# Softmax sums over transposes, rows on ScalarE, one-hots in one instruction, and maxima products spread over the score tiles

### What does this kernel compute?

```python
x = x + xattn(layernorm(x), ctx, ...)
x = x + ffn(layernorm(x), ...)

def xattn(queries, keys, values):          # heads of 16 columns
    q, k, v = (queries @ Wq + bq), (keys @ Wk + bk), (values @ Wv + bv)
    weights = softmax(einsum('bhld,bhsd->bhls', q, k) * SCALE)
    return einsum('bhls,bhsd->bhld', weights, v) @ Wo + bo

def ffn(x):                                # K = 2 of E = 8 experts
    probs = softmax(xf @ Wg)
    topv, topi = top_k(probs, K)
    gates = topv / sum(topv)
    pos = cumsum(one_hot(topi)) at the chosen expert, minus 1
    dest = where(pos < cap, topi * cap + pos, dropped)
    buf[dest] = xf
    h = gelu(einsum('ecd,edh->ech', buf, W1) + b1)
    y = einsum('ech,ehd->ecd', h, W2) + b2
    return sum over K of y[dest] * gate
```

### What was edited?

The softmax sums, which a product with ones has left in dt (32 rows per group of heads, each sum repeated 8 times), are no longer inverted where they lie: TensorE transposes dt so that tokens lie on partitions, VectorE inverts 64 numbers per partition, ScalarE copies each one 16 times, and TensorE transposes the result back, in place of a product with a selection matrix. The first normalization's rows move from VectorE to ScalarE (scale and bias, the bias from GpSimd). The eight coarse one-hots become one instruction, and the token's weight moves from them to the fine ones; for the last chunk five of the eight fine ones are made by VectorE. The 16 maxima products, which stood in pairs, stand one on each side of the value product of tiles 3 to 10. Statistics, rows and maxima are put in another order on VectorE, the table product moves from tile 8 to tile 10, its addition behind the choice of experts, and the filler products of the last step are fewer.

```diff
-T_Q, T_NEGMAX = 1, 8
-T_MAX = (3, 3, 4, 4, 5, 6, 7, 7)
+T_Q, T_NEGMAX = 1, 11
+T_MAX = (3, 4, 5, 6, 7, 8, 9, 10)
-T_TABLE = 8
+T_TABLE = 10
+T_XN = 10
+LAST_LO = 3
...
         def pe_table(pe, j):
             pe.wait_ge(cs["tables_clear"], 2)
-            pe.wait_ge(s["hi_hot"], after(TOPK * SUB * j))
-            pe.wait_ge(s["lo_hot"], after(TOPK * SUB * j))
+            pe.wait_ge(s["hi_hot"], after(j))
+            if j == NCH:
+                pe.wait_ge(s["lo_half"], TOPK * SUB - LAST_LO)
+                pe.wait_ge(s["lo_hot"], TOPK * SUB * (j - 1) + LAST_LO)
+            else:
+                pe.wait_ge(s["lo_hot"], after(TOPK * SUB * j))
...
+        def pe_sums(pe, j):
+            pe.wait_ge(s["dt_ready"], after(NG * (j + 1)))
+            pe.wait_ge(s["over"], after(j))
+            for i in range(SUB):
+                mm = pe.transpose(banks[0][:, P * i:P * i + P], dt[:, P * i:P * i + P], ident)
+            mm.then_inc(s["dtt_psum"], 1)
...
                 if a_on and t in T_MAX:
-                    pe_maxima(pe, a, ba, T_MAX.index(t))
+                    pe_maximum(pe, a, ba, 2 * T_MAX.index(t))
                 if b_on and t >= 2:
                     pe_values(pe, k, n, t - 2, not f_on)
+                if a_on and t in T_MAX:
+                    pe_maximum(pe, a, ba, 2 * T_MAX.index(t) + 1)
...
                         mm.then_inc(s["q_psum"], 1)
+                        if f_on and m == 0:
+                            pe_sums(pe, j)
+                if f_on and not a_on and t == T_Q:
+                    pe_sums(pe, j)
                 if f_on and t == T_SPREAD:
                     if not b_on:
-                        pe_busy(pe, 5)
-                    pe.wait_ge(s["rd_ready"], after(j + 1))
-                    pe.wait_ge(s["over"], after(j))
+                        pe_busy(pe, 4)
...
                     for m in range(2):
-                        pe.matmul(banks[m][:], cc[:, C_SEL + P * m:C_SEL + P * m + P], rd[:], start=True, stop=True)\
-                          .then_inc(s["rb_psum"], 1)
+                        pe.wait_ge(s["rde_ready"], after(2 * j + m + 1))
+                        for i in range(SUB):
+                            mm = pe.transpose(banks[m][:, P * i:P * i + P], rde[:, i, P * m:P * m + P], ident)
+                        mm.then_inc(s["rb_psum"], 1)
...
+            if b_on:
+                pe_values(pe, k, n, NT - 2, not f_on)
             if ln_on and not a_on:
                 pe.wait_ge(cs["ident"], 16)
...
             if b_on:
-                pe_values(pe, k, n, NT - 2, not f_on)
                 pe_values(pe, k, n, NT - 1, not f_on)
...
             steps(pe, pe_step)
-            pe_busy(pe, 5)
+            pe_busy(pe, 3)
             pe_table(pe, NCH)
...
+        def act_normalize(act, c):
+            act.wait_ge(s["xn_nb"], after(c + 1))
+            act.wait_ge(s["xt_psum"], after(KC * c))
+            for i in range(SUB):
+                act.activation(xn[:, i, :], xt[:, i, :], ACT.Identity, bias=nb[:, i:i + 1],
+                               scale=rs[:, i:i + 1]).then_inc(s["xn_ready"], 1)
...
+                if f_on and t == T_Q:
+                    act.wait_ge(s["rd_ready"], after(j + 1))
+                    act.wait_ge(s["rb_psum"], after(2 * j))
+                    for m in range(2):
+                        act.activation(rde[:, :, P * m:P * m + P].rearrange("p i (h w) -> p i h w", w=HD),
+                                       rd[:, :, 8 * m:8 * m + 8].rearrange("p i (h w) -> p i h w", w=1)
+                                       .to_broadcast([P, SUB, 8, HD]), ACT.Copy).then_inc(s["rde_ready"], 1)
...
+                if ln_on and t == T_XN:
+                    act_normalize(act, a + 1)
...
             if f_on:
-                dve.wait_ge(s["dt_ready"], after(NG * (j + 1)))
+                dve.wait_ge(s["dtt_psum"], after(j + 1))
...
-                dve.wait_ge(s["rb_psum"], after(2 * j))
-                dve.reciprocal(rd[:], dt[:]).then_inc(s["rd_ready"], 1)
-            if k == NCH:
-                ffn["low"](dve, 1)
+                dve.wait_ge(s["rde_ready"], after(2 * j))
+                dve.reciprocal(rd[:], banks[0][:].rearrange("p (i h r) -> p i h r", i=SUB, r=8)[:, :, :, 0])\
+                   .then_inc(s["rd_ready"], 1)
...
                     dve.tensor_tensor(ot[:, m, :], banks[m][:], ou[:, m, :], ALU.mult).then_inc(s["ot_ready"], 1)
+            if k == NCH:
+                ffn["low"](dve, 1)
             if a_on:
                 dve.wait_ge(s["negmax"], after(4 * a))
                 maxima(dve, a, 0)
-                maxima(dve, a, 1)
...
-            for pair in range(2, 4):
+            for pair in range(1, 3):
                 if a_on:
                     maxima(dve, a, pair)
                 if f_on:
-                    statistics(dve, x1, j, st2, "x2", range(2 * pair - 4, 2 * pair - 2))
+                    statistics(dve, x1, j, st2, "x2", range(2 * pair - 2, 2 * pair))
             if f_on:
                 aggregate(dve, j, st2, mv2, "x2")
             if a_on:
-                for pair in range(4, 8):
-                    maxima(dve, a, pair)
+                maxima(dve, a, 3)
+            if ln_on:
+                dve.wait_ge(s["x_loaded"], after(16 * (a + 2)))
+                statistics(dve, xt, a + 1, st, "xn", range(0, 2))
+            if a_on:
+                maxima(dve, a, 4)
+            if f_on:
+                dve.wait_ge(s["x2_rs"], after(j + 1))
...
+                for i in range(SUB):
+                    dve.tensor_scalar(row[:, v, i, 0:D], x1[:, i, :], mv2[:, i, 0:1], rs2[:, i:i + 1],
+                                      ALU.subtract, ALU.mult).then_inc(s["x2_ready"], 1)
+            if a_on:
+                maxima(dve, a, 5)
+            if ln_on:
+                statistics(dve, xt, a + 1, st, "xn", range(2, SUB))
+                aggregate(dve, a + 1, st, mv, "xn")
+            if a_on:
+                maxima(dve, a, 6)
+                maxima(dve, a, 7)
...
             if f_on:
-                add_table(dve, j)
                 if k == NCH:
                     ffn["low"](dve, 3)
                 choose(dve, j)
+                add_table(dve, j)
             if ln_on:
-                dve.wait_ge(s["xn_rs"], after(a + 2))
-                dve.wait_ge(s["xt_psum"], after(KC * (a + 1)))
-                for i in range(SUB):
-                    dve.tensor_scalar(xn[:, i, :], xt[:, i, :], mv[:, i, 0:1], rs[:, i:i + 1],
-                                      ALU.subtract, ALU.mult).then_inc(s["xn_ready"], 1)
...
-            for r in range(TOPK):
-                for i in range(SUB):
-                    dve.tensor_scalar(hi_hot[:, SUB * r + i, :], cc[:, C_HI:C_HI + NTILES],
-                                      hi[:, SUB * r + i:SUB * r + i + 1], cc[:, C_W + i % 2:C_W + i % 2 + 1],
-                                      ALU.is_equal, ALU.mult).then_inc(s["hi_hot"], 1)
+            dve.tensor_tensor(hi_hot[:], bcast(cc[:, C_HI:C_HI + NTILES].rearrange("p (a n) -> p a n", a=1),
+                                               [P, TOPK * SUB, NTILES]),
+                              bcast(hi[:].rearrange("p (c a) -> p c a", a=1), [P, TOPK * SUB, NTILES]),
+                              ALU.is_equal).then_inc(s["hi_hot"], 1)
+            dve.wait_ge(s["lo_ready"], after(j + 1))
+            for c in range(LAST_LO if j == NCH - 1 else TOPK * SUB, TOPK * SUB):
+                dve.tensor_scalar(lo_hot[:, c, :], cc[:, C_LO:C_LO + TT], lo[:, c:c + 1],
+                                  cc[:, C_W + c % 2:C_W + c % 2 + 1], ALU.is_equal, ALU.mult).then_inc(s["lo_half"], 1)
...
-                for c in range(TOPK * SUB):
-                    pool.tensor_scalar(lo_hot[:, c, :], cc[:, C_LO:C_LO + TT], lo[:, c:c + 1], None, ALU.is_equal)\
+                for c in range(TOPK * SUB if k < NCH else LAST_LO):
+                    pool.tensor_scalar(lo_hot[:, c, :], cc[:, C_LO:C_LO + TT], lo[:, c:c + 1],
+                                       cc[:, C_W + c % 2:C_W + c % 2 + 1], ALU.is_equal, ALU.mult)\
                         .then_inc(s["lo_hot"], 1)
...
+            if name == "xn":
+                pool.tensor_scalar(ng[:], moments[:, :, 0], -1.0, None, ALU.mult).then_inc(s["xn_ng"], 1)
+                pool.wait_ge(s["xn_rs"], after(c + 1))
+                pool.wait_ge(s["xn_ng"], after(c + 1))
+                pool.tensor_tensor(nb[:], ng[:], root[:], ALU.mult).then_inc(s["xn_nb"], 1)
```

More of the change, by code:

```diff
@@ L78 @@
 C_TRI = C_ID + P
-C_SEL = C_TRI + P
-C_BLK = C_SEL + 2 * P
+C_BLK = C_TRI + P
 C_ON = C_BLK + 8 * S
@@ L95, in constants @@
     c[:, C_TRI:C_TRI + P] = np.triu(np.ones((P, P)), 1)
[L96 to L99, removed]
     for h in range(8):
@@ L115, in constants @@
     return c
-COUNTS = """xn_stats xn_mv xn_ve xn_rs xn_ready xt_psum xt_ready q_psum q_hi q_lo max_psum max_read negmax
```

(48 more changed lines are left out.)

### What did one profiled run look like?

How to read it: one execution, slowest core, us unless ns; L and a number is a source line. 1 busy time by engine, 2 the same in 40 slices (tenths; PEclk the granted TensorE clock), 3 DMA queues, 4 the chain that set the end, 5 groups by cost and what they waited for, 6 DMA issues and landing times.

```text
span 773.6 us, 12224 instructions
## 1 busy us (share of the span) xinstructions
PE 717.9 (93%) x4223; PEld 581.8 (75%) x4223; DVE 452.2 (58%) x1157; ACT 348.9 (45%) x668; POOL 375.2 (48%) x365
## 2 busy tenths in 40 slices
PE   7786999999999988889999999999999999999993
PEld 3342555555565544549999999999999999999993
DVE  4783787888878757624735535447455365374431
ACT  2144344463544544115555455555455454555551
POOL 2430141323413054061766774757757668576643
PEclk9899999999999999789999999999999999999997
DMA  5676646737564553131342621512415325122222
GB/s 167 153 198 201 151 114 153 197 97 195 160 150 111 141 184 101 50 120 57 66 128 25 157 45 26 156 16 45 138 26 146 60 24 167 30 40 40 44 28 25
DMA packets 55910, 79.93 MB, mean 103 GB/s; under 512 B 20875, under 2 KB 45509, under 8 KB 53681
## 3 DMA queue, kind: packets, MB, share of 16 engines
q1 hardware_dynamic: 40057, 59.79, 26.8%
q0 software_dynamic: 14784, 17.47, 13.7%
q10 hardware_dynamic: 1008, 1.90, 1.0%
HBM read 40.56 MB, written 20.05 MB: 78 GB/s over the span
## 4 chain that ended last, share of the span: by engine, by line
PE 36%; POOL 12%; issue 8%; DVE 3%; ACT 1%; DMA 0%; POOLq 0%; DVEq 0%; ACTq 0%
PE bank L1136 18%; PE bank L1120 16%; POOL out L1286 5%; POOL xin L1261 4%; POOL b2g L1277 2%; DVE ys L1222 2%; PE bank L1104 1%; DVE hl L1232 0%; DMA xin<-rows,near 0%; PE bank L632 0%; POOL xr L999 0%; PE bank L565 0%; POOL xin L1295 0%; ACT hh L1177 0%; DVE hi_hot L953 0%
## 5 line engine op out<-in xcount | busy, mean ns | idle before, releaser
L1232 DVE TENSOR_TENSOR hl<-hf,hh 128x360 fp32r<-128x360 f32 x192 | 115.1, 605 | 193.1 <-ACT hf L1177 193.0
L1177 ACT ACTIVATE hh<-bank,b1s 128x360 fp32r<-128x360 f32 x192 | 107.8, 561 | 194.3 <-issue 102.1
L1286 POOL DMA_INDIRECT out<-ys,near x72 | 132.2, 1837 | 129.3 <-DVE ys L1222 114.6
L1136 PE MATMUL bank<-w2h,hh 128*120 128x256 f32 x576 | 162.5, 282 | 3.9 <-DVE ys L1222 3.5
L1136 PE MATMUL bank<-w2h,hl 128*120 128x256 f32 x576 | 161.9, 281 | 0.0
L1136 PE MATMUL bank<-w2l,hh 128*120 128x256 f32 x576 | 161.9, 281 | 0.0
L1136 PEld LDWEIGHTS bank<-w2h,hh 128*120 128x120 f32 x576 | 104.6, 182 | 6.5 <-issue 5.4
L1261 POOL DMA_INDIRECT xin<-rows,near x72 | 93.9, 1305 | 29.9 <-issue 22.9
L706 ACT ACTIVATE pr<-bank 102x512 f32<-102x512 f32 (+1 forms) x96 | 56.0, 593 | 113.7 <-PE bank L516 113.4
L1177 ACT ACTIVATE hf<-bank,b1s 128x360 f32<-128x360 f32 x192 | 106.3, 553 | 0.0
L1136 PEld LDWEIGHTS bank<-w2l,hh 128*120 128x120 f32 x576 | 104.7, 182 | 0.0
(11 more groups left out here) (132 smaller groups left out, 1011.2 us busy)
## 6 DMA issues: line engine op xcount, KB each, us to landing
qs<-qh SPq DMA_DIRECT2D x90, 128.0 KB
w1raw<-w SPq DMA_DIRECT2D x8, 1024.0 KB, 4.8
w2raw<-w SPq DMA_DIRECT2D x8, 1024.0 KB, 7.3
qs<-ql SPq DMA_DIRECT2D x45, 128.0 KB
rows<-row SPq DMA_DIRECT2D x8, 528.0 KB, 3.4
xt<-x SPq DMA_DIRECT2D x8, 512.0 KB, 6.3
xr<-x SPq DMA_DIRECT2D x8, 512.0 KB, 5.2
out<-x SPq DMA_DIRECT2D x8, 512.0 KB, 3.2
```

The lines of the kernel that those rows point to most:

```text
L1136: mm = pe.matmul(YB[t][0:TT, 0:D], h_[:, m % NH, TT * t:TT * t + TT], w_[eo][:, m, :], start=first, stop=final)
L1177: act.activation(h_[:, m % NH, 0:n], HB[at % 3][:, 0:n], ACT.Gelu_apprx_tanh, bias=b1s[:, e, m:m + 1]).then_inc(s[ready], 1)
L1232: dve.tensor_tensor(hl[:, m % NH, 0:n], hf[:, m % NH, 0:n], hh[:, m % NH, 0:n], ALU.subtract)\
L1286: pool.indirect_dma_start(out[:, :], bass.IndirectOffsetOnAxis(ap=near[eo][:, 3 * c + t:3 * c + t + 1].bitcast(U32), axis=0), ys[0:TT, y0, ...
```

### How fast was the old version?

| | |
|---|---|
| time, median of 3 | 777.09 us (773.75 to 778.42) |
| the profiled execution: time, span | 775.43 us, 773.6 us |
| PE busy, PEld busy | 717.9 us (93%), 581.8 us (75%) |
| DVE busy | 452.2 us (58%) |
| ACT busy | 348.9 us (45%) |
| POOL busy | 375.2 us (48%) |
| mean granted clock of TensorE | 0.968 |

### Did it help?

Change in run time: +1.1%.

The changed kernel took 784.77 us (median; 784.11 to 785.09) where the kernel before took 776.53 us in the same comparison: a ratio of 1.0106, 95% interval 1.0074 to 1.0137. It is slower by about 1%. Its profiled execution took 784.11 us with a span of 782.3 us, 8.7 us more than before.

The account below looks back on a forecast made before the run. The prediction took TensorE and VectorE to pace each other in attention's full steps: 17 us from six steps plus about 5 us at the end, 777 - 22 = 755 us. It predicted 756 us, 8 times in 10 between 743 and 772 us.

Parts of the forecast that it names:

- that VectorE paces the full steps: Attention's full steps: VectorE and TensorE pace each other; 5.8 us less VectorE cuts 33.17 to about 30.4 us, 17 us over six.
- that spreading the maxima only takes waits away: Full steps: two maxima per score tile let VectorE read one bank while TensorE works on values; most bank waits go.
- the place of the stalls: Full steps: about 2 us of stalls where the table product stands right behind the last maximum.
- the end, in its total: Chain without overlap behind the last scores: shorter reciprocal and cheaper one-hots together give about 5 us.
- The two terms: At the end: reciprocal about 1.5 us; one-hots 1.4 us, plus about 2 us from fewer on GpSimd.
- The rival that the prediction named: In-order ScalarE holds up exponentials, TensorE starves at two places, a step grows 1.5 us: about 786 us; slower 0.07.

### Why was the prediction wrong?

The prediction was 756 us with a range of 743 to 772 us and a chance of 0.07 for slower; the kernel took 784.77 us, 1.06% more than before.

**The step that failed: that VectorE paces the full steps.** The prediction took TensorE's recorded 31.63 us in a step of 33.17 us for a generous figure, put its real work at 28.5 us, and from 5.8 us less of VectorE made 2.8 us a step, 17 us in six. The size of VectorE's relief was nearly right: its busy time in five steps fell from 135.04 to 108.73 us, 5.3 us a step. Its worth was not. In five steps of the kernel before, TensorE's matmuls visibly waited 5.7 us for VectorE in all (2.2 us for maxima, 2.0 for rows, 1.5 for the reciprocal), and its idle time was 5.96 us of 166.52 us. Its weight loads, recorded apart, stood longer, in part while an earlier product was still recorded as busy (total, times, longest):

```profile
PEld bank L544 <- DVE mx L774: 22.1, 55, 0.9
PEld bank L625 <- DVE row L838: 6.2, 5, 1.2
PEld bank L607 <- DVE rd L786: 4.5, 5, 1.3
```

The offload reached only the last of these. With the sums, rows and one-hots changed but the maxima and VectorE's order left as before, VectorE was busy for 25.5 us less in five steps, and TensorE's weight loads stood as long for its maxima and rows:

```profile
PEld bank L543 <- DVE mx L809: 22.4, 54, 0.9
PEld bank L642 <- DVE row L874: 6.2, 5, 1.3
```

Its matmuls waited 2.0 us for maxima and 2.1 us for rows, as before, and 1.4 us for ScalarE's copies of the sums in place of the reciprocal; the weight loads there stood 5.4 us, with no releaser recorded. So how long TensorE stands for the maxima did not follow from how much other work VectorE has. The one step at full clock took 32.73 us, against 32.98 us: 5.1 us of VectorE bought 0.25 us. TensorE's own work does not explain this: the four selection products of such a step, 2.0 us, had become transposes of 1.7 us. The kernel was then 0.6% faster (768.96 us against 773.91 us), and all of that came from outside the five full steps, which took 171.19 us against 166.52 us.

The Trainium skill (Perfetto Trace Analysis, Identifying the Most-Contended Engine) warns that matmul busy time is a poor measure of how close TensorE is to its limit. The trace agrees: with the maxima spread out, TensorE is busy in a full step for 30.32 us instead of 31.63 us at full clock, and only 0.3 us of the difference lies in the transposes, so some 1 us of the busy time had been waiting. Whether the further 1.8 us that the prediction took off were work or waiting is not shown; the new kernel's weight loads still stood 8.1 us for maxima in five steps.

**The second step that failed: that spreading the maxima only takes waits away.** It did take waits away: the weight loads of maxima stood 8.1 us in five steps instead of 22.1 us. But the last maximum moved from tile 7 to tile 10, their transposes from tile 8 to tile 11, and the rows that the next step's first score needs are now sent 3.6 to 5.0 us ahead of it, where they were sent 7.1 to 8.5 us ahead. The first score so waits 7.2 us in five steps, where it had waited for nothing. The prediction named the table product behind the last maximum as the place of the stalls; that wait is real (2.9 us in five steps) but the smaller one. Moving only ScalarE's copy of these rows ahead of two other copies gave 4 us back (780.77 us), 2.9 us of it in the five steps, which shows the send on the path.

**What the granted clock did.** The clock stood at 2.4 or at 1.2 GHz, and an average mixes the two. In the changed kernel's five steps it averaged 0.93, against 0.98 before: by estimate, 174.71 us at 0.07 and 166.52 us at 0.02 below full make 12.2 and 3.3 us of full-clock time lost. So TensorE's busy time came out the same (160.96 and 160.56 us) although a full-clock step has 1.3 us less of it. The late rows and the clock share the 8.2 us of the five steps, and no run separates them cleanly. Without the clock a loss remains: the one step at full clock took 34.44 us, where full-clock steps before took 32.97 to 33.34 us. And with the maxima paired again, or packed one tile earlier, the five steps ran at 0.99 and were as long (175.84 and 175.45 us).

**What was not foreseen at all: the start.** The way to the first output product became 5.3 us longer, 2.3 us of it ahead of the first score. Of these, 1.3 us show at the first query product, whose rows now come from ScalarE with a bias from GpSimd; and in the step before the first scores ScalarE copies the maxima behind its new rows, which stood 10.72 us for their bias. In the first step with scores the statistics of the next chunk were put between the maxima. The load of x comes late there, VectorE stands 6.59 us for it with half the maxima unread behind it, and TensorE 6.68 us. The stall can't be removed by itself: with only these statistics moved back the kernel took 789.82 us. ScalarE then stood 5.55 us for the new rows in that step, ahead of the copy of the maxima, and came to this copy 3.5 us later in the step before it; the first output product came 2.4 us later still. With the maxima early again, the same move brought the first output product from 84.22 to 78.82 us and the time from 780.65 to 777.18 us.

**What was right: the end, in its total.** The prediction gave about 5 us to the chain behind the last scores, by the reciprocal (1.5 us) and the one-hots (3.4 us). From the end of the last value product to the experts it fell from 44.5 us (298.0 to 342.5 us) to 40.6 us (310.6 to 351.2 us). But 2.9 us of this lie ahead of the last output product, where the sums are inverted, and 1.0 us behind it, where the one-hots are. The two terms missed in opposite directions, so that the total came near is in part luck.

**The rival that the prediction named**, ScalarE holding the exponentials until VectorE and GpSimd deliver, at about 786 us, came near in its number but not by its mechanism. In five steps ScalarE has no recorded wait for the rows' bias or for the reciprocals; TensorE's matmuls stood 0.6 us for the spread sums and none for an exponential, and its weight loads 2.4 us for exponentials, where it had been 0.5 us. What ScalarE's rows did hold up was the copy of the maxima, at the start. With ScalarE's additions all in place (18.4 us a step instead of 15.6) the offload alone was faster than before.

**The main cause of the outcome**, then, is the new order, not the moved work. The span grew by 8.7 us: 5.3 us to the first output product, 8.2 us in five full steps, less 4.8 us at the end. The runs take it apart by kernel: the whole change 1.0106; with the placing of the maxima undone 1.0055; with the statistics of the first steps back as well 0.9999; with VectorE's old order as well 0.9937. Taken back in this order, each part of the new order gives about half a per cent, and they hang together: spread maxima reach the next step late, and paired ones run into a VectorE order that has sums and statistics between its reads (11.7 us of waits for banks in five steps, against 2.2 us before). Packing the spread maxima one tile earlier kept both, at 783.93 us.

**What stays open.** Why the clock fell in some steps and not in others was not settled: a step of the changed kernel with 1.4 us of idling averaged 0.90 and one with 4.1 us 1.00, and the full-clock steps before had 1.3 to 1.6 us. The offload alone, with 8.12 us of idling in five steps, had 0.96 where the kernel before, with 5.96 us, had 0.98. Whether spread maxima pay where their rows reach the next step in time was not tried. With the copy of the rows moved ahead, the two steps in which no keys follow them took 33.34 and 32.91 us at full clock, level with before.

### What carries over to other kernels?

Before pricing the relief of an engine, add up what the bounding engine waits for it in the stretch in question, weight loads too, and ask of each wait whether the change touches it. Here busy times made 14 us in five steps look possible; the matmuls' visible waits were 5.7 us, and of the waits, visible or not, the offload reached only those for the reciprocal. A product that is spread out ends later, so look for who needs its last result: a DMA on an in-order queue with its completion behind it, and the next step's first instruction behind that. And where in-order engines share a list of places, moving one instruction can move its wait to another engine, so undo parts together before a part is judged alone.

### What did the runs show of the hardware?

- VectorE's reciprocal took 3,340 ns for 128x512 and 558 ns for 128x64, more than twice the 0.25 us that the prediction estimated. An estimate by these two is 6.2 ns a column and about 160 ns beside, though the small one reads PSUM and the large one SBUF.
- One instruction making 128x576 one-hots in bf16 took 751 ns, where eight of 128x72, which also multiplied by a weight, had taken 2.06 us together.
- GpSimd's one-hot with a second operation took 806 ns on average, where the one with a single operation took 602 ns, so the fine one-hots cost GpSimd more per instruction than before.
- ScalarE took 588 ns for a 128x256 row with scale and bias, where VectorE had taken 407 ns.
